# Four steps per turn in TensorE's expert loops, each expert number loaded just ahead of its product

### What is the reference?

```python
def _L0_ffn_ref(x, w_gate, W1, b1, W2, b2):          # x: 7296 tokens x 256, E = 8, hidden 1024
    gate = softmax(flat_x @ w_gate.T)
    topk_scores, topk_idx = top_k(gate, 2)
    cw = (one_hot(topk_idx, 8) * topk_scores[..., None]).sum(axis=1)
    h = gelu(einsum('td,edh->teh', flat_x, W1) + b1, approximate=False)
    y = einsum('teh,ehd->ted', h, W2) + b2
    return einsum('ted,te->td', y, cw)
...
h = concatenate([tok(x), txt(x_txt)], axis=1)
h = h + silu(s4_conv(layernorm(h)) + layernorm(h) * D)
h = h + ffn(layernorm(h))
```

### What does the change do?

TensorE's two loops take four steps per turn in place of two (7 and 7 turns in place of 14 and 16), and two steps more run ahead of the first loop. One number is loaded ahead of each W1 product; the one for a turn's first W2 product is loaded between the turn's first two products. The wait on the late weights is for 4i, once per turn of four steps, in place of 2i - 1 once per turn of two, and the wait for all of them between the loops is gone. The other engines' programs are unchanged.

```diff
-            def step(k, s, half, e0, e1, first):
-                w1_product(k + 1, 1 - s, e1, 32 * half + 32 * (1 + s), False)
-                w2_product(k, s, e0, None if first else k - 1)
-
-            ex = experts_of(0, 3)
-            step(0, 0, 0, ex[0], ex[1], True)
-            step(1, 1, 0, ex[1], ex[2], True)
-            with pe.Fori(1, LATE // 2 + 1) as i:
-
-                pe.wait_ge(S["late_low"], 2 * i - 1)
-                ex = experts_of(2 * i, 3)
-                step(2 * i, 0, i, ex[0], ex[1], False)
-                step(2 * i + 1, 1, i, ex[1], ex[2], False)
-            pe.wait_ge(S["late_low"], LATE)
-            with pe.Fori(LATE // 2 + 1, NT // 2 - 1) as i:
-                ex = experts_of(2 * i, 3)
-                step(2 * i, 0, i, ex[0], ex[1], False)
-                step(2 * i + 1, 1, i, ex[1], ex[2], False)
-            ex = experts_of(NT - 2, 2)
-            w1_product(NT - 1, 1, ex[1], 16 * NT, False)
-            w2_product(NT - 2, 0, ex[0], NT - 3)
-            w2_product(NT - 1, 1, ex[1], NT - 2)
+            def expert(k):
+                return experts_of(k, 1)[0]
+
+            def steps(k, n, half, first):
+
+                e = [None] * (n + 1)
+                for m in range(n):
+                    e[m + 1] = expert(k + m + 1)
+                    w1_product(k + m + 1, 1 - m % 2, e[m + 1], 32 * half + 32 * (1 + (m + 1) // 2), False)
+                    if m == 0:
+                        e[0] = expert(k)
+                    w2_product(k + m, m % 2, e[m], None if first else k + m - 1)
+
+            steps(0, 2, 0, True)
+            steps(2, 2, 1, False)
+            with pe.Fori(1, LATE // 4 + 1) as i:
+
+                pe.wait_ge(S["late_low"], 4 * i)
+                steps(4 * i, 4, 2 * i, False)
+            with pe.Fori(LATE // 4 + 1, NT // 4 - 1) as i:
+                steps(4 * i, 4, 2 * i, False)
+            steps(NT - 4, 2, NT // 2 - 2, False)
+            e = [expert(NT - 2), expert(NT - 1)]
+            w1_product(NT - 1, 1, e[1], 16 * NT, False)
+            w2_product(NT - 2, 0, e[0], NT - 3)
+            w2_product(NT - 1, 1, e[1], NT - 2)
```

### What does the profiler show before the change?

One profiled execution on the slowest core, in us unless ns is written; L12 is line 12 of the kernel. 1 busy time (PEld: TensorE's weight loads), 2 busy tenths in 40 slices (PEclk: granted clock), 3 DMA queues, 4 the chain that ended last, 5 costly groups with the idle time before them and its releaser, 6 DMA issues.

```text
span 1050.8 us, 27114 instructions
## 1 busy us (share of the span) xinstructions
PE 910.5 (87%) x8357; PEld 784.0 (75%) x8358; DVE 676.4 (64%) x1721; ACT 393.0 (37%) x760; POOL 468.3 (45%) x404
## 2 busy tenths in 40 slices
PE   6997759917444899999999999999999999999994
PEld 4765549917322788888888888888888888888884
DVE  8997443799699565656666565655556464655552
ACT  1115886639410443434334342323323232323320
POOL 6655440000001265655656555554545555554543
PEclk9999989957555899999999999999999999999997
DMA  8950000084650455555655554444444434444432
GB/s 233 204 110 1 1 1 3 2 285 137 194 125 5 98 128 120 121 125 111 133 118 127 119 120 85 72 77 76 69 81 68 80 67 78 72 71 81 68 64 31
DMA packets 128337, 98.80 MB, mean 94 GB/s; under 512 B 84026, under 2 KB 116289, under 8 KB 128161
## 3 DMA queue, kind: packets, MB, share of 16 engines
q0 software_dynamic: 26448, 39.21, 22.3%
q1 hardware_dynamic: 78140, 43.30, 16.3%
q10 hardware_dynamic: 23704, 15.72, 5.2%
HBM read 48.92 MB, written 32.49 MB: 77 GB/s over the span
## 4 chain that ended last, share of the span: by engine, by line
PE 70%; DVE 18%; issue 4%; POOL 4%; ACT 2%; DMA 1%; DVEq 0%; POOLq 0%; SPq 0%; ACTq 0%
PE PS L1257 11%; PE PS L1259 11%; PE PS L1258 11%; PE PS L1274 10%; PE PS L1272 10%; PE PS L1273 10%; PE PS L1188 3%; POOL std_all L391 1%; PE PS L1135 1%; DVE stats_all L826 1%; DVE arena L984 1%; DVE arena L797 1%; DVE arena L981 1%; POOL ring_arena L405 1%; ACT arena L557 1%
## 5 line engine op out<-in xcount | busy, mean ns | idle before, releaser
L608 ACT ACTIVATE arena<-PS,b_sb 128x256 f32<-128x256 f32 x512 | 214.9, 471 | 436.2 <-PE PS L1259 425.3
L443 POOL DMA_INDIRECT out_rows<-arena,sid x128 | 240.6, 1879 | 285.3 <-DVE arena L1073 252.9
L1257 PE MATMUL PS<-arena 128*128 128x256 f16 x1024 | 280.3, 274 | 31.5 <-DMA arena<-arena 18.4
L1258 PE MATMUL PS<-arena 128*128 128x256 f16 x1024 | 280.0, 273 | 0.0
L1259 PE MATMUL PS<-arena 128*128 128x256 f16 x1024 | 280.0, 273 | 0.0
L1272 PE MATMUL PS<-arena 128*128 x1024 | 279.1, 273 | 0.0
L1273 PE MATMUL PS<-arena 128*128 x1024 | 279.1, 273 | 0.0
L1274 PE MATMUL PS<-arena 128*128 x1024 | 279.1, 273 | 0.0
L429 POOL DMA_INDIRECT arena<-rows,sid x128 | 140.6, 1099 | 222.7 <-DVEq L1021 181.0
L1065 DVE SCALAR_TENSOR_TENSOR arena<-PS,arena 128x512 f32<-128x512 f32 x64 | 44.3, 692 | 243.5 <-issue 229.5
L1052 DVE TENSOR_TENSOR arena<-arena 128x512 f16<-128x512 f32 x256 | 177.3, 693 | 8.8
(11 more groups left out here) (220 smaller groups left out, 946.2 us busy)
## 6 DMA issues: line engine op xcount, KB each, us to landing
ring_arena<-in_wts SPq DMA_DIRECT2D x28, 512.0 KB, 3.7
out_rows<-arena ACTq DMA_DIRECT2D x1, 7296.0 KB, 23.6
arena<-in_xP SPq DMA_DIRECT2D x18, 384.0 KB, 9.9
rows<-arena ACTq DMA_DIRECT2D x1, 3840.0 KB, 13.3
rows<-arena ACTq DMA_DIRECT2D x1, 2304.0 KB, 8.7
arena<-in_wts SPq DMA_DIRECT2D x4, 512.0 KB, 5.5
arena<-rows,sid POOLq DMA_INDIRECT x128, 2.8
arena<-arena SPq DMA_TRANSPOSE x128
```

Of the source, the lines that this page charges most:

```text
L443: pool.indirect_dma_start(out, bass.IndirectOffsetOnAxis(ap=sid[:, c:c + 1], axis=0), ys[k % 2][:, D * u:D * (u + 1)], None, compute_op=AL ...
L608: nc.scalar.activation(hg[q][:, 256 * c:256 * (c + 1)], bank(2 + q, 256, 256 * c), ACT.Gelu, bias=b1_sb[:, bass.ds(e * FCH + (2 * q + c), 1)],
L1257: t.matmul(dst, hi, xhi[s][:, 256 * c:256 * (c + 1)], start=c == 0, stop=False)
L1258: t.matmul(dst, hi, xlo[s][:, 256 * c:256 * (c + 1)], start=False, stop=False)
```

### How long did it take before?

| What | Value |
|---|---|
| Median time, three runs | 1054.96 us |
| The profiled execution: time, span | 1052.84 us, 1050.8 us |
| TensorE matmul busy, share of the span | 910.5 us, 87% |
| TensorE weight loads, VectorE, ScalarE, GpSimd busy | 75%, 64%, 37%, 45% |
| Chain that ended last | PE 70%, DVE 18%, issue 4%, POOL 4% |
| First and last product of the expert part start | 346.13 us, about 1031.9 us |
| 900 to 922 us: TensorE busy, granted clock | 21.61 of 22.00 us, 1.00 |
| Instruction queue q8 over the whole span | 25 packets, 0.41 MB |
| Load of a chunk of weights, issue to landing | 3.7 us (median of 28) |

### What happened to the run time?

Change in run time: -1.8%.

The kernel takes 1034.57 us after the change (median of 4 runs, 1033.73 to 1035.93) against 1053.43 us before (4 runs, 1050.70 to 1055.54). The ratio is 0.9823, with a 95% interval of 0.9804 to 0.9842: faster by 18.9 us. The profiled execution took 1035.93 us, with a span of 1033.9 us.

A forecast was written before the change was run, and what follows sets the result against it. TensorE was taken as the bound from 346 to about 1032 us. From 1055.0 us, 9.6 for fewer boundaries and 1.5 for cheaper loads were subtracted, giving 1043.9 us; predicted 1044.0 us, range 1040.0 to 1049.0 us.

The forecast's parts named there:

- the prediction's mechanism: At TensorE's loop turn boundaries, time is lost at the jumps and loop entries, so fewer turns save 9.6 us.
- TensorE is the bound, and only time between its matmuls counts: From 346 to about 1032 us TensorE issues products 0.11 us apart; every other engine is idle part of that time.
- What the gaps of before cost, 17.8 us: Entries and jumps of TensorE's two loops before the change: each loses issue time plus about 0.16 us, together 17.8 us.
- Half as many boundaries save 9.6 us: Two entries and six jumps in each loop remain, losing 8.2 us instead of 17.8 us.
- One number in place of three saves up to 0.2 us per boundary, 1.5 us in all: At each of 14 boundaries one register load replaces three, saving up to 0.2 us, about 1.5 us together.
- Register loads without a jump are free, so a boundary's cost is the jump's: The tail's load of two numbers at 1021 us shows no gap, so loads moved inside a turn should cost nothing.
- The wait for 4i late weights does not hold: The wait asks for work that VectorE starts a whole step, about 10.5 us, earlier, so it should not delay TensorE.
- The way to the other side, a longer body that is fetched anew each turn: Twelve jumps each wait about 3 us for code, 36 us, giving about 1080 us; slower by over 0.5% had chance 0.09.

### Why the prediction had the direction right and the size too small

The main cause of the 18.9 us is that fewer expert numbers are loaded at a turn boundary: TensorE's sequencer, which reads the program ahead of the matmuls, then finishes its work there inside its lead of 1.95 us (2.5 us of work before, 1.5 us after), and all thirty issue gaps close. With turns of two steps kept and only the loads changed, so that each brings one number, ahead of the matmuls that use it, the kernel took 1035.98 us against 1054.04 us before; the change as a whole takes 1034.57 us against 1053.43 us. The ratios, 0.9829 and 0.9823, have intervals that overlap almost wholly. In the trace, all thirty gaps are gone with the thirty turn boundaries still in place.

The third and fourth columns are read at one boundary of the second loop; the fifth adds up every boundary of the trace, the step out of the loop included.

| Numbers loaded at the top | Turns of | Sequencer work, lead (us) | Lost there (us) | Lost in all (us) | Boundaries | Time (us) |
|---|---|---|---|---|---|---|
| 3 (before) | 2 steps | 2.5, 1.95 | 0.55 | 18.0 | 30 | 1054.04 |
| 2 | 2 steps | 2.03, 1.95 | 0.08 | 3.3 | 30 | 1038.64 (one run) |
| 1 | 2 steps | 1.5, 1.94 | 0 | 0 | 30 | 1035.98 |
| 5 | 4 steps | 2.9, 1.94 | 0.97 | 14.4 | 14 | 1050.05 |
| 3 | 4 steps | 2.5, 1.94 | 0.56 | 8.7 | 14 | 1044.8 |
| 1 (the change) | 4 steps | 1.5, 1.95 | 0 | 0 | 14 | 1034.57 (before: 1053.43) |

The direction was right, but it does not speak for the prediction's mechanism: fewer jumps and cheaper loads both give it, and with every jump kept and only the loads changed the whole gain is there.

The points of the prediction, one by one:

- **TensorE is the bound, and only time between its matmuls counts.** Right. 18.0 us of gaps went, the expert part became 18.2 us shorter and the kernel 18.9 us faster. Nothing else took over: the trace after has no issue gap and no wait of TensorE between the first and the last expert matmul, and it is busy for all of the 22 us from 900 to 922.
- **What the gaps of before cost, 17.8 us.** Right: reading them from start to start, 0.16 us more than the idle that the profile prints, accounts for every kernel here. Beside the kernel with turns of two and single loads, which has none, gaps of 18.0, 14.4, 8.7 and 3.3 us go with times 18.1, 14.1, 8.8 and 2.7 us longer (the last from one run).
- **Half as many boundaries save 9.6 us.** Right only for a kernel that keeps the load of three: turns of four with that load took 1044.8 us, 9.2 us less than before. In the change there was no such share, because no boundary costs anything, whatever their number.
- **One number in place of three saves up to 0.2 us per boundary, 1.5 us in all.** This is the term that failed. It was mis-sized, because it went by the load alone as a small extra to the jump: the sequencer's work fell from 2.5 to 1.5 us, by 1.0 us, 0.47 of it in the load and 0.5 in the register work on the two other numbers. The whole loss of every remaining boundary (0.55 us in the second loop) vanished, with some 0.45 us to spare. On the 14 boundaries left that is the 8.2 us that the prediction still counted as lost; 1043.9 less the 6.7 us beyond its 1.5 is 1037.2 us. Of the other 2.6 us, 1.6 us is that the sum started from 1055.0 us and the kernel before took 1053.43 us in the comparison; the last 1.0 us is within the spread of its runs (1050.7 to 1055.5).
- **Register loads without a jump are free, so a boundary's cost is the jump's.** The first half held for loads of one or two numbers only: those inside a turn and the one in the tail show no gap. The second half does not follow. The tail, where no gap was seen, loads two numbers and falls out of its loop; the boundaries load three and jump. Both are work of the same sequencer and share one lead, and a cost that begins at a threshold cannot be split between its parts by comparing one case under it with one over it. The prediction's own sum held the counterexamples: the entries into the two loops, with no jump back before them but three numbers to load, lost 0.39 and 0.55 us. With turns of four steps and the load of three kept, the steps behind the second loop lost 0.22 us in the same way. And the sequencer's own records of the kernel before price the parts: from 718.1 us the jump takes 0.5 us, the load of three 0.8 us, the work on the three numbers 0.9 us and the addresses 0.3 us. The prediction did not look at them.
- **The wait for 4i late weights does not hold.** Right: no wait appears.
- **The way to the other side, a longer body that is fetched anew each turn.** It did not come. The change's code needs 33 packets of the instruction queue where it needed 25, eight more for the eight steps more that stand in it, so a body of four steps is about four packets. The queue's row from 686 to 735 us, the second loop's first turn and the start of its second, is this:

```profile
q8 instruction: 3, 0.05, 0.4%
```

From 735 to 980 us, five turns and more, it has no row at all. The first loop shows the same: four packets from 395 to 437 us, its first turn, and none from 437 to 686 us. The Trainium skill, in "Runtime: NRT & Kernel Launch", section "Instruction fetch mechanics", gives TensorE 128 KiB of instruction memory, 2048 instructions, refilled in blocks of 16 KiB. The trace agrees as far as it goes: four packets of 16 KB come once and stay. The same section says elsewhere that this memory is only two such blocks and that a taken branch out of them waits for a fetch; for TensorE the measurement decides against that, as the twelve jumps over some four packets cost no gap.

### What carries over to other kernels?

When the bounding engine pauses at each turn of a loop and the profile says only "issue", list what its sequencer does there (branch, register loads, checks, addresses) and set that sum against its lead over the engine. In these kernels the loss was only what exceeded the lead: moving a fifth of the work away (2.5 to 2.03 us) removed most of it and two fifths (to 1.5 us) all, while halving the number of turns removed half. Spread loads of registers over the stretches in which the sequencer is well ahead, one ahead of each use, before making the loop body longer.

### What did the runs show of the hardware?

- A load of numbers from SBUF into TensorE's registers took 0.30 us for one (now and then up to 0.52), 0.54 to 0.56 us for two, 0.77 to 0.79 us for three, and 0.58 to 0.62 us for five: not a fixed price per number. Why five come faster than three was not tried. Each number then took another 0.29 us of register work and range check, and this part did grow with their count.
- The sequencer was 1.94 to 1.95 us ahead at every turn's end of all six kernels, whatever it had to do there: 18 matmuls at 0.11 us. "Advanced Engine Details and Errata" of the Trainium skill, section "Engine Queue Depths", gives TensorE a queue of 64. Each matmul has a weight load of its own, so the lead seen here is about 36 instructions, fewer than 64; what holds it at that was not tried.
- A branch that was taken took 0.207 to 0.242 us, the first of a loop the longest, and one that fell out of its loop 0.076 us after the change (at 981.4 us, for one) and 0.083 us before. A whole jump, with the counter's work, is 0.5 us and is hidden when little else stands beside it.
